# Layer-2 queries and keys: projected feature-major and stacked by transfers through DRAM, in place of token-major projection and TensorE transposes

**Profile.** The page is one execution under the profiler, slowest core; times in us unless marked ns, Lnnn a source line. Parts: engine busy times, 40 slices in busy tenths (PEclk is TensorE's granted clock), DMA queues, the critical chain, the costliest instruction groups (busy, mean ns, idle before and its releaser), DMA issues.

```text
span 714.9 us, 11767 instructions
## 1 busy us (share of the span) xinstructions
PE 638.3 (89%) x4640; PEld 481.6 (67%) x4644; DVE 408.4 (57%) x780; ACT 335.8 (47%) x625; POOL 162.9 (23%) x130
## 2 busy tenths in 40 slices
PE   7768889789868998869799999899999999999995
PEld 3547766554466554558569888788778867778862
DVE  1675446642587424565360138766777887777623
ACT  1544542343344323523453446666666754566520
POOL 1007630040000220000010000444354433345411
PEclk9978999999999999989999999999999999999998
DMA  8810030000011301910000510100000000000000
GB/s 266 296 59 2 2 118 1 2 1 0 1 60 24 97 17 47 229 20 2 1 1 1 138 39 1 59 1 2 1 1 1 2 1 16 16 1 2 1 0 31
DMA packets 29943, 27.84 MB, mean 39 GB/s; under 512 B 18368, under 2 KB 20160, under 8 KB 29888
## 3 DMA queue, kind: packets, MB, share of 16 engines
q1 hardware_dynamic: 29888, 27.08, 12.9%
HBM read 26.03 MB, written 1.05 MB: 38 GB/s over the span
## 4 chain that ended last, share of the span: by engine, by line
PE 71%; DVE 15%; ACT 8%; issue 4%; DMA 1%; POOL 1%; SPq 0%; POOLq 0%; ACTq 0%; DVEq 0%
PE psum L1272 13%; PE psum L1544 5%; PE psum L1511 4%; PE psum L1278 4%; PE psum L1280 4%; PE psum L1279 4%; PE psum L1299 3%; PE psum L1346 3%; DVE nmax L819 3%; PE psum L1339 3%; PE psum L1529 3%; PE psum L1348 2%; PE psum L1500 2%; PE psum L1530 2%; PE psum L1501 2%
## 5 line engine op out<-in xcount | busy, mean ns | idle before, releaser
L685 POOL TENSOR_TENSOR att<-att,xrden 128x768 f32<-128x768 f32 x64 | 93.9, 1467 | 189.0 <-DVE xrden L978 189.0
L1092 ACT ACTIVATE att<-psum 128x1536 f32<-128x1536 f32 x32 | 46.4, 1449 | 72.0 <-PE psum L1350 72.0
L698 POOL TENSOR_TENSOR stats<-stats,powers 128x1 f32<-128x1 f32 x24 | 16.8, 702 | 261.1 <-DVE stats L717 261.1
L970 DVE TENSOR_REDUCE xnb<-psum 128x1 f32<-128x768 f32 x64 | 61.0, 954 | 22.9 <-PE psum L1502 22.7
L1346 PE MATMUL psum<-att 96*128 96x256 bf16 (+1 forms) x256 | 60.2, 252 | 5.3 <-ACT att L1092 4.4
L1233 ACT ACTIVATE att<-psum,xnb 128x768 f32<-128x768 f32 x64 | 57.8, 903 | 11.7 <-DVE xnb L970 11.6
L1348 PE MATMUL psum<-npartT,tables 96*128 96x256 bf16 (+1 forms) x256 | 58.2, 249 | 0.0
L1272 PE MATMUL psum<-wts,xT 128*128 128x512 f32 x128 | 56.7, 595 | 0.0
L1511 PE MATMUL psum<-identf,att 128*128 128x128 f32 x384 | 52.6, 273 | 4.3 <-DVE wxqlow_b L987 4.2
L1023 ACT ACTIVATE att<-tmp 128x1536 bf16<-128x1536 f32 (+1 forms) x16 | 20.3, 1267 | 66.7 <-DVE vaug L786 40.4
L1350 PE MATMUL psum<-tables 128*128 128x128 bf16 x256 | 51.3, 223 | 0.0
(11 more groups left out here) (212 smaller groups left out, 1585.8 us busy)
## 6 DMA issues: line engine op xcount, KB each, us to landing
wts<-in_wxq SPq DMA_DIRECT2D x16, 144.0 KB, 2.6
wts<-in_wxo SPq DMA_DIRECT2D x4, 576.0 KB, 8.1
wts<-in_ctx SPq DMA_DIRECT2D x1, 2048.0 KB, 10.1
wts<-in_wo SPq DMA_DIRECT2D x2, 1024.0 KB, 9.5
wts<-in_wf SPq DMA_DIRECT2D x2, 1024.0 KB, 10.3
wts<-in_ctxT SPq DMA_DIRECT2D x1, 2048.0 KB, 7.7
wts<-in_wqkv SPq DMA_DIRECT2D x4, 384.0 KB, 5.6
xT<-in_xT SPq DMA_DIRECT2D x4, 256.0 KB, 4.7
```

The lines of the kernel that those rows point to most:

```text
L685: nc.gpsimd.tensor_tensor(v, v, xrden[:, u % 4:u % 4 + 1].to_broadcast([P, KEYS]), ALU.mult).then_inc(xnorm_ready, 1)
L970: V.tensor_reduce(xnb[:, u % 4:u % 4 + 1], ps[:, 0:KEYS], AX.X, ALU.max, negate=True).then_inc(xnb_ready, 1)
```

**Old kernel.**

- median of 3 runs: 716.86 us (713.69 to 717.71)
- the profiled execution: 716.64 us, span 714.9 us
- mean granted TensorE clock: 0.976
- TensorE matmul busy: 638.3 us, 89%
- VectorE busy: 408.4 us, 57%
- ScalarE busy: 335.8 us, 47%
- GpSimd busy: 162.9 us, 23%
- chain that ended last: TensorE 71%, VectorE 15%, ScalarE 8%, issue 4%, DMA 1%
- HBM read, written: 26.03 MB, 1.05 MB

**Computes.**

```python
x = _layernorm(x + _L0_attn_ref(x, ...))      # 32 query heads, 8 key heads, rotary embedding
x = _layernorm(x + _L0_xattn_ref(x, ctx, ...))
x = _layernorm(x + _L0_ffn_ref(x, ...))
x = _layernorm(x + _L1_attn_ref(x, ...))      # here
x = _layernorm(x + _L1_xattn_ref(x, ctx, ...))
x = _layernorm(x + _L1_ffn_ref(x, ...))

def _L1_attn_ref(x, Wq, bq, Wk, bk, Wv, bv, Wo, bo):
    q = (x @ Wq.T + bq).reshape(b, l, h, hd).transpose(0, 2, 1, 3)
    k = (x @ Wk.T + bk).reshape(b, l, h, hd).transpose(0, 2, 1, 3)
    v = (x @ Wv.T + bv).reshape(b, l, h, hd).transpose(0, 2, 1, 3)
    scores = jnp.einsum('bhqd,bhkd->bhqk', q, k) / math.sqrt(hd)
    scores = jnp.where(causal, scores, -jnp.inf)
    att = jax.nn.softmax(scores, axis=-1)
    out = jnp.einsum('bhqk,bhkd->bhqd', att, v)
    return out.transpose(0, 2, 1, 3).reshape(b, l, d) @ Wo.T + bo
```

**Patch.** For each batch row and each of the four chunks c of 128 features (8 heads), a step `qk` computes queries and keys with features on the partitions and 256 tokens in the free dimension, in one PSUM bank. ScalarE writes the high part to `feats` with the bias added, VectorE writes the rest, ScalarE the middle part (`qklow`), VectorE the low part. SyncE stores each part to a DRAM tensor and loads it back to the rows of `qstack` and `kstack` where it belongs: per chunk three stores and twelve loads, each load 16 partitions x 8 heads x 256 tokens of bf16 (64 KB). `peak` of the second layer waits for the twelve loads of its chunk. The values have a token-major step of their own (`projv`). The steps `proj`, `rope`, `split1`, `split2`, `stack` are left to the first layer; the lists in `AFTER` are new.

```diff
     def project(b):
         t0, t1 = tiles(b)
-        return [("proj", 1, t0), ("rope", 1, t0)] + split(1, t0) + [("proj", 1, t1)]
+        return [("qk", b, 0), ("qk", b, 1), ("qklow", b, 0), ("qk", b, 2), ("qklow", b, 1), ("qk", b, 3), ("qklow", b, 2),
+                ("projv", t0), ("qklow", b, 3), ("projv", t1)]
...
-    attend = weave([("heads", 1, 0)] + work(6) + work(7) + flush() + [("heads", 1, 1)],
-                   [("rope", 1, 3)] + split(1, 3) + stack(6, 0) + stack(6, 1) + peak(6, 0) + peak(6, 1) + stack(7, 0)
-                   + peak(6, 2) + stack(7, 1) + peak(6, 3) + ready(6) + peaks(7) + ready(7), AFTER["ahead3"])
-    s += weave(attend, finish(1, 0) + each("xT", 0, 3), AFTER["batch0x"])
+    attend = weave([("heads", 0, 0)] + work(2) + work(3) + flush() + [("heads", 0, 1)] + work(4) + work(5) + flush()
+                   + [("heads", 1, 0)] + work(6) + work(7) + flush() + [("heads", 1, 1)],
+                   [st for n in range(3, 8) for st in peaks(n) + ready(n)], AFTER["ahead"])
+    s += weave(attend, finish(0, 0) + [("ctxsum", 0), ("ctxsum", 1)] + quantised(0) + feed(0) + project(0)
+               + finish(0, 1) + quantised(1) + feed(1) + project(1) + finish(1, 0) + each("xT", 0, 3), AFTER["batch"])
...
+        feats_out = nc.dram_tensor("feats", [B, DC, 3, P, 2, SEQ], BF16).ap()
...
+            slots = (((0, 1, 2), (0, 3, 5)), ((3, 4), (1, 4)), ((5,), (2,)))
+
+            def store(b, c, part):
+
+                sp.wait_ge((qk_high, qk_mid, qk_low)[part], b * DC + c + 1)
+                sp.dma_start(feats_out[b, c, part], feats[:, b, part, c, :, :]).then_inc(feats_stored[part], 16)
+
+            def load(b, c, part):
+
+                sp.wait_ge(feats_stored[part], 16 * (b * DC + c + 1))
+                if part == 0:
+                    filled(sp, ("probs", b, 1 - b, 2 * c + 1))
+                for which, stack in enumerate((qstack, kstack)):
+                    src = feats_out[b, c, part, :, which, :].rearrange("(h d) t -> d h t", d=HD)
+                    for s in slots[part][which]:
+                        sp.dma_start(stack[s * HD:(s + 1) * HD, c * 8:(c + 1) * 8, :], src).then_inc(stacked[c], 16)
+
+            def stacks(b):
+
+                for c in range(DC):
+                    store(b, c, 0)
+                    if c:
+                        load(b, c - 1, 2)
+                    store(b, c, 1)
+                    load(b, c, 0)
+                    store(b, c, 2)
+                    load(b, c, 1)
+                load(b, DC - 1, 2)
...
+                    dve.wait_ge(qk_high, n + 1)
+                    V.scalar_tensor_tensor(rest[:, n % 2, 0, :], ps[:, 0:SEQ], bqk[:, 0, c:c + 1],
+                                           feats[:, b, 0, c, 0, :], ALU.add, ALU.subtract)
+                    release(V.scalar_tensor_tensor(rest[:, n % 2, 1, :], ps[:, SEQ:2 * SEQ], bqk[:, 1, c:c + 1],
+                                                   feats[:, b, 0, c, 1, :], ALU.add, ALU.subtract), st)
...
+                    A.activation(feats[:, b, 0, c, 0, :], ps[:, 0:SEQ], ACT.Identity, bias=bqk[:, 0, c:c + 1])
+                    A.activation(feats[:, b, 0, c, 1, :], ps[:, SEQ:2 * SEQ], ACT.Identity,
+                                 bias=bqk[:, 1, c:c + 1]).then_inc(qk_high, 1)
...
+                    cols, rows = slice(c * P, (c + 1) * P), slice(b * SEQ, (b + 1) * SEQ)
+                    for i, wt in enumerate((wq1, wk1)):
+                        ins = product(ps[:, i * SEQ:(i + 1) * SEQ], [(wt[:, kc, cols], xT[:, kc, rows]) for kc in range(DC)])
+                    give(ins, st)
...
+                    if k == "peak" and L == 1 and g % 2 == 0:
+                        pe.wait_ge(stacked[g // 2], 12 * 16 * (b + 1))
```

More of the change, by code:

```diff
@@ L74 @@
 AFTER = {
-        "start": [9, 9, 9, 9, 9, 11, 14, 16, 16, 16],
-        "ahead0": [0, 1, 3, 5, 6, 6, 6, 6, 7, 8, 11, 12, 13, 15, 16, 16],
-        "ctxq": [1, 3, 4, 7, 7, 18, 19, 19],
[9 rows of a table removed]
+        "start": [8, 9, 9, 9, 9, 10, 13, 14, 15, 15],
+        "ahead0": [0, 1, 3, 5, 5, 6, 6, 6, 7, 9, 11, 12, 14, 15, 15, 16],
+        "ctxq": [0, 0, 0, 0, 7, 7, 7, 31],
+        "ahead": [2, 4, 5, 7, 7, 7, 18, 18, 18, 18, 18, 18, 19, 20, 22, 24, 24, 25, 32, 34, 35, 35, 35, 35, 35,
+        36, 38, 40, 41, 42],
+        "batch": [1, 2, 3, 3, 3, 4, 4, 6, 7, 10, 10, 11, 12, 14, 15, 15, 16, 16, 16, 16, 17, 19, 19, 20, 20, 20,
[3 rows of a table added]
         "queries": [2, 4, 4, 4],
@@ L93, with kslot @@
 }
[L96 to L107, removed]
+def kslot(L, h):
+    return h if L == 1 else H - KV0 + h // (H // KV0)
+STACK_PARTS = [("q", 0), ("q", 1), ("k", 0)]
 def weave(main, filler, after):
@@ L272, in plan_psum @@
         if k == "proj":
-            take(st, "B" if st[1] == 0 and st[2] > 0 else "A")
+            take(st, "B" if st[2] > 0 else "A")
         elif k == "stack":
-            for part in stack_parts(st[1]):
-                take(st + part, spread_stack(*st[1:4]).get(part, "R"))
+            for part in STACK_PARTS:
+                take(st + part, "O0" if st[2:4] == (0, 0) and part[0] == "k" else "R")
         elif k == "peak":
@@ L283, in plan_psum @@
             take(st, "B")
-        elif k in ("peakT", "values", "attnT", "out", "ctxsum", "quantT", "quantmm", "xT",
+        elif k in ("qk", "projv", "peakT", "values", "attnT", "out", "ctxsum", "quantT", "quantmm", "xT",
                    "ctxK", "ctxV", "latK", "latV", "xq"):
@@ L393, in decoder_kernel @@
         tmp = sb("tmp", [P, 16 * KB])
+        rest = tmp[:, 0:4 * KB].rearrange("p (i w t) -> p i w t", i=2, w=2)
         atok = tmp[:, 8 * KB:12 * KB].rearrange("p (i n) -> p i n", i=TB)
@@ L408, in decoder_kernel @@
                         (wxqlow_b[:, 0:6 * KB], xlow_r[:, 0:6 * KB])))
-        bq1, bk1, bv1, bo1, bf0 = (bias[:, i * D:(i + 1) * D] for i in range(5))
+        bqk = bias[:, 0:2 * DC].rearrange("p (w c) -> p w c", w=2)
+        bv1, bo1, bf0 = (bias[:, i * D:(i + 1) * D] for i in range(2, 5))
         bf1 = bf0
@@ L460, in decoder_kernel @@
         tok_ready = sem("tok_ready")
+        qk_high, qk_mid, qk_low = sem("qk_high"), sem("qk_mid"), sem("qk_low")
+        feats_stored = [sem(f"feats_stored{s}") for s in range(3)]
+        stacked = [sem(f"stacked{c}") for c in range(DC)]
         npart_ready = sem("npart_ready")
@@ L489, in decoder_kernel, with heads_of @@
         stored = sem("stored")
-        def heads_of(L, t):
-            n = (H + (KV0 if L == 0 else H)) * HD
+        def heads_of(t):
+            n = (H + KV0) * HD
             return tmp[:, t % 2 * n:(t % 2 + 1) * n]
@@ L523, in stack_names @@
         def stack_names(L, b, half):
-            return [("stack", L, b, half, tl) + part for tl in range(TB) for part in stack_parts(L)]
+            return [("stack", L, b, half, tl) + part for tl in range(TB) for part in STACK_PARTS]
         def wait_xvalue(eng, t, n):
@@ L596, in _ @@
             w(bf0, row("bf0"), "bf0")
-            for dst, name in ((bq1, "bq1"), (bk1, "bk1"), (bv1, "bv1")):
-                w(dst, row(name), "bq1")
+            for i, name in enumerate(("bq1", "bk1")):
+                for c in range(DC):
+                    w(bqk[:, i, c:c + 1], io[name][c * P:(c + 1) * P].rearrange("(p o) -> p o", o=1), "bq1")
+            w(bv1, row("bv1"), "bq1")
             w(bo1, row("bo1"), "bo1")
@@ L606, in _ @@
             w(wv1, chunks("wv1"), "wv1")
+            stacks(0)
             filled(sp, ("out", 0, NT - 1))
@@ L620, in _ @@
             w(bf1, row("bf1"), "bf1")
-            filled(sp, ("proj", 1, NT - 1))
+            stacks(1)
+            filled(sp, ("projv", NT - 1))
             w(ctxT, chunks("ctxT"), "ctxT")
@@ new lines, in _ @@
+                    if t >= 2:
+                        dve.wait_ge(part2_ready, 2 * (t - 1))
+                        dve.wait_ge(tok_ready, 2 * (t - 1))
+                    if t == 0:
+                        arrived(dve, "consts")
+                    nh = H + KV0
+                    src = ps[:, 0:nh * HD].rearrange("p (h d) -> p h d", h=nh)
+                    rot = heads_of(t)
+                    crs = tmp[:, 2 * nh * HD:3 * nh * HD]
+                    crs_h = crs.rearrange("p (h d) -> p h d", h=nh)
@@ new lines, in _, with over_heads @@
+                    cos, sin = rope[:, t % TB, 0, :], rope[:, t % TB, 1, :]
+                    def over_heads(a):
+                        return a.unsqueeze(1).broadcast_to([P, nh, a.shape[-1]])
+                    V.tensor_tensor(rot.rearrange("p (h d) -> p h d", h=nh), src, over_heads(cos), ALU.mult)
+                    V.tensor_tensor(crs_h[:, :, 0:8], src[:, :, 8:16], over_heads(sin[:, 0:8]), ALU.mult)
+                    V.tensor_tensor(crs_h[:, :, 8:16], src[:, :, 0:8], over_heads(sin[:, 8:16]), ALU.mult)
@@ new lines, in _ @@
+                    if t == 0:
+                        dve.wait_ge(cleared, 3)
+                    link(V.tensor_copy(vaug[:, t, 0:KV0, 0:HD],
```

(156 more changed lines are left out.)

79 lines of the change are left out of this document (6 added, 73 removed), and 12 rows, old and new, of the table AFTER.

**Predicted.** TensorE was taken to bound the kernel, except where it waits for copies of transposes in the second layer's two stack-making stretches. 716.9 - 34 (transposes, idle, clock) + 14 (transfer waits) = 697 us, range 684 to 712.

**Outcome.** Change in run time: -4.1%.

The changed kernel takes 687.13 us, the median of four runs (684.1 to 687.96), beside 716.39 us for the kernel before. The ratio is 0.9593 with a 95% interval of 0.957 to 0.9616, so 29.3 us are gone. The profiled execution took 684.1 us, its span is 682.2 us.

The account below looks back on a forecast made before the run.

Parts of the forecast that it names:

- 18 us for the removed transposes, nearly all in line: Second layer, TensorE: removing 256 of the 416 transposes takes out 18 us of its work, nearly all in line.
- 14 us of idle time ahead of the transposes and in the low stretches: Second layer's stack making, both batch rows: TensorE's idle of about 7 us per low slice, 14 in all, can go.
- The clock: After the later low slice: clock 0.87 for about 40 us, at most 5 us, regained only without a new hole.
- 14 us of new waits for transfers: Second layer: TensorE waits 4 to 10 us per batch row for transfers, more in the second, taking back about 14 us.
- 30 to 42 us from the first projection to the last landing: Second layer's transfers, per batch row: the last chunk lands an estimated 30 to 42 us after the first projection.
- some 20 to 30 us: TensorE's other work between first projection and last chunk's landing: projections, values, remaining attention, heads, feed steps, 20 to 30 us.
- The strongest way to end slower: Slow issues plus store-to-load round trips: chunk over 15 us, each row waits 20 us or more, about 722 us; slower: 0.08.
- the forecast's other terms: Whole kernel without the new transfer waits: removed transposes, idle time and clock, together 34 us off 716.9 us.

**Why the prediction was right in direction and too careful in size.**

The kernel got faster by 29.3 us, 716.4 to 687.1 us; 697 us had been forecast, a gain of about 20 us. The main cause of the gain is the second layer's 256 transposes and the copies behind them, which left a line in which TensorE sets the pace: put back into the changed kernel, where nothing used their results, the transposes took it to 698.8 us, and together with their copies by VectorE and ScalarE to 703.7 us, 16.5 of the 29.3 us, 11.7 of them by the transposes alone. The other large part is where the peaks of batch row 1 stand: with transposes and copies, and that row in its old order, where peaks also wait for the copies of their half, the kernel took 714.4 us, beside 714.2 us for the kernel before in the same runs. So the three together account for the gain, to within the 2 us by which the kernel before moved from one set of runs to the other, and the token-major making of the bf16 parts, which was not put back, has no price of its own that can be measured beside that of its successor. In the stretch of the trace in which the second layer's stacks are made and used, both batch rows together, TensorE was busy for 141.9 us and idle for 28.7 us before the change, 123.4 and 16.8 us after it: the transposes are the work that went, copies and order the idle time.

Point by point:

- **18 us for the removed transposes, nearly all in line.** The work was sized rightly (TensorE busy for 17.7 us less), its place in the main. Of 17.3 us of transposes put back, 11.7 us reached the end by the medians, 13.3 us by the trace's stretches. Part of the rest fell into waits for VectorE, the longest of which shrank from 5.6 to 3.8 us; where all of it went is not shown.
- **14 us of idle time ahead of the transposes and in the low stretches.** About the size of what copies and order cost together (4.9 and 10.7 us), but the mechanism was seen only by half, so the size came out partly by luck. The prediction put it down to waits for copies. TensorE did wait for them before the change (5.8 us in row 1, and 2.8 us for the reductions of its peaks), but the same copies cost only 4.9 us where other steps stand between them; what laid them bare was the order. Feature-major stacks are complete for a group of heads at a time, so in the changed kernel the first peaks of row 1 can stand earlier, two among the last steps of row 0's attention and two among its output projection. With these four moved behind both, and no transpose added, the kernel took 696.5 us, 9.3 us more: the reductions of four peaks then run one behind the other on VectorE, and TensorE waits up to 3.5 us. Whether the kernel before could have had that order was not tried; there each half's stacks needed both token tiles of the row.
- **The clock.** Row 1 did lose its low clock (0.87 from 300 to 340 us before, 1.00 after). But row 0, which had kept its full clock before, now has one long hole, the 5.6 us wait for VectorE's normalisation and quantisation, and the clock fell to 0.86 from 200 to 220 us behind it. The mean granted clock is 0.976 in both profiled executions, so the clock as a whole gave nothing back. These means mix the two levels: right behind the hole, from 200 to 204 us, the granted clock was 0.50 (1.2 GHz), and from 208 us on 1.00 (2.4 GHz). On both sides TensorE had waited before the clock fell. This is what the Trainium skill says of the clock in "TensorE: Matmul & The Clock Gate", Part 1: the engine's activity decides between a full and a half clock. The trace agrees: the pairs of score matmuls stood about 0.53 us apart behind the hole in row 0 and 0.29 us in row 1. Which waits bring the clock down is not shown: row 0 before the change was busy for 12.53 of 20 us, in waits of up to 2.2 us, at a clock of 1.00, and row 1, with waits of up to 2.8 us, for 12.05 of 20 us at 0.87.
- **14 us of new waits for transfers. This is the step that failed.** The transfers took about as long as was thought, 30 to 42 us from the first projection to the last landing: row 0's first projection begins at 155.5 us and its last load is issued by 193.9 us, row 1's at 244.7 and 286.8 us, and a load lands 2.4 us after its issue, so 40 and 44 us. What was mis-sized is the work of TensorE meanwhile, "some 20 to 30 us" between the first projection and the last chunk's use. In row 1 of the changed kernel the first projection begins at 244.7 us and the first peak of the last chunk at 295.7 us, 51 us of which TensorE is busy for 49.8, and chunks are needed one after the other, not all at once. The measured wait was none. SyncE's timeline of row 1 has, for the loads that complete the four chunks (start, time for all issues, count),

```profile
262.63 0.92 SPq L590 DMA_DIRECT2D att<-feats  x2
...
271.70 0.92 SPq L590 DMA_DIRECT2D att<-feats  x2
...
279.04 0.93 SPq L590 DMA_DIRECT2D att<-feats  x2
...
283.82 2.99 SPq L590 DMA_DIRECT2D att<-feats  x6
```

and TensorE's timeline has the first matmul of the peaks that need them:

```profile
267.44 0.22 PE L1397 MATMUL psum<-att 96*128 96x128 bf16 x1
...
278.36 0.22 PE L1397 MATMUL psum<-att 96*128 96x128 bf16 x1
...
288.13 0.22 PE L1397 MATMUL psum<-att 96*128 96x128 bf16 x1
...
295.74 0.23 PE L1397 MATMUL psum<-att 96*128 96x128 bf16 x1
```

  With 2.4 us to land, the chunks are there about 2, 4, 6 and 7 us before they are used: hidden, but at first not by much. With every load cut in two, 27 transfers for a chunk in place of 15, TensorE waited 11.9 us for them, 11.3 of it in row 1, and the kernel took 701.7 us.
- **The strongest way to end slower**, chunks of over 15 us that both rows wait for, did not come near: a chunk took 7 to 9 us on the queue, and even with the loads cut in two (12.7 to 14.1 us) row 0 waited only 0.6 us.
- **The reworked lists of the first layer** are no part of the gain: with the old ones the changed kernel took 685.4 us.

With the wait for transfers at none, the forecast's other terms give 716.9 - 34 = 683 us, 4 us below what was measured; the part of the transposes that was hidden (17.3 us less 11.7 to 13.3 us) is of that size, though no run separates it from the new hole. The forecast of 697 us was 10 us too high because the one large term on the other side, the wait for transfers, came to nothing.

**What to carry to other kernels.**

Reshaping by transfers was worth its many small transfers here, where TensorE sets the pace and the data is used piece by piece: count the issues, and lay the landing of each piece against its own first use in the timeline, not the landing of the last against the end of the work. Ask too what a new layout allows in order: here about a third of the gain came from peaks that could stand earlier, under work of the row before. When work is put back to price a change, put it back in stages (the engine's work, its copies, its place) until the old time is reached; a sum that closes also shows, to within the spread between runs, what had no price. Then look whether the old waits are back too: three of TensorE's waits in row 1 were, at 4.5, 2.8 and 1.4 us beside 4.4, 2.8 and 1.4 us before the change.

**What the runs showed of the hardware.**

- A transfer of 64 KB in rows of 512 bytes took SyncE about 0.46 us to issue in a series, and one of 32 KB the same (5.54 us for twelve); they landed after 2.4 and 1.8 us. So for these two sizes the time on the queue went by the number of transfers, and only the landing by their bytes. The Trainium skill, in "SBUF — State Buffer" under "The DMA setup-cost knee", gives about 2 us fixed and a term by bytes; an estimate from it is 2.15 us for 64 KB, near the trace's 2.4 us. For 32 KB the trace's 1.8 us is below that fixed part, and the trace decides.
- Runs of one kernel spread with the clock: thirteen runs of the kernel before took from 712.3 us (mean granted clock 0.980) to 718.2 us (0.972), the slower ones nearly always at the lower clock. It is not the whole of the spread: the kernel in the old order with transposes and copies took 713.5 and 715.8 us at the same 0.970. Differences of 3 us between single executions say nothing here; the stretches of the trace compared better than the spans.
